# Storing expert results by token with an indirect write, instead of gathering them for each token

## What was changed

The row that is dispatched becomes 257 wide where it was 256: the last number is the place of its result, token number plus 1600 for a token's second expert (in the first stage the second expert's 1600 is added later, for rows behind the count of first choices). The unused rows of the table carry numbers beyond the 3200 results. Each result tile is then written straight to its places in a new table (by_token) by an indirect DMA of GpSimd, 128 rows at a time: four for an expert in the first stage, one for a tile in the second, and each batch waits for the one before to have landed. At the end of each stage SyncE and ScalarE's queue load the table back in eight plain transfers, a quarter for each of the two results; ScalarE multiplies the second results by their weights, VectorE adds the first and then the second, 1024 columns at once. The first stage's table is cleared beforehand by seven transfers. The diff's core:

```diff
+WIDE = (D + 1, D + 1)
+TOKENS = 2 * B * S
...
-    def scatter(self, pool, rows_in, some=(0, 1, 2, 3)):
-
-        for k, s in ((m // 2, m % 2) for m in some):
-            pool.indirect_dma_start(out=rows_in[:, :], in_=self.rows[0:S, s * D:(s + 1) * D], in_offset=None,
-                                    out_offset=bass.IndirectOffsetOnAxis(ap=self.scat[0:S, k, s:s + 1], axis=0)
-                                    ).then_inc(self.dispatched, 16)
+    def number(self, pool, j, k):
+
+        ids = self.rows[0:S, :].rearrange("p (s w) -> p s w", s=2)[:, :, D]
+        self.pool_own.link(pool, self.nc.gpsimd.tensor_scalar(ids, self.T["unique"][0:S, 0, :], float(2 * S * j + k * B * S), None,
+                                                              ALU.add))
+
+    def scatter(self, pool, rows_in, j):
+
+        for k in range(2):
+            if k and self.n:
+                pool.wait_ge(self.dispatched, 64 * j + 32)
+            if self.wide > D and (self.n or k == 0):
+                self.number(pool, j, k)
+            for s in range(2):
+                pool.indirect_dma_start(out=rows_in[:, :], in_=self.rows[0:S, s * self.wide:(s + 1) * self.wide], in_offset=None,
+                                        out_offset=bass.IndirectOffsetOnAxis(ap=self.scat[0:S, k, s:s + 1], axis=0)
+                                        ).then_inc(self.dispatched, 16)
...
 # first expert stage (n = 0)
-    def pool_gather(pool, stores):
-        ...
+    def load_back(eng, k):
+        for s in range(2):
+            eng.wait_ge(y_out[s], 64 * E // 2)
+        for q in range(Norm.GROUPS):
+            first = k * B * S + q * Norm.PER * S
+            eng.dma_start(back(k, q).rearrange("p (b d) -> p b d", d=D),
+                          Y[first:first + Norm.PER * S, :].rearrange("(b s) d -> s b d", s=S)).then_inc(back_in[q], 16)
+
+    def scale_second(act, q):
+        act.wait_ge(back_in[q], 32)
+        for b in range(Norm.PER):
+            o = back(1, q)[:, b * D:(b + 1) * D]
+            c = q * Norm.PER + b
+            ins = nc.scalar.activation(o, o, ACT.Identity, scale=weight[0:S, 1, c:c + 1])
+        ins.then_inc(scaled, 1)
+
     def combine(dve):
-        for b in range(B):
-            s = b % NG
-            dve.wait_ge(gathered[s], 32 * (b // NG + 1))
-            x = T["x"][0:S, b * D:(b + 1) * D]
-            own.link(dve, nc.vector.scalar_tensor_tensor(x, got[0][s][0:S, :], weight[0:S, 0, b:b + 1], x, ALU.mult, ALU.add))
-            nc.vector.scalar_tensor_tensor(x, got[1][s][0:S, :], weight[0:S, 1, b:b + 1], x, ALU.mult,
-                                           ALU.add).then_inc(added, 1)
-            if b % 4 == 3:
-
-                dve.wait_ge(added, b + 1)
-                norm.moments(dve, b // 4, T["x"])
-                norm.scales(dve, b // 4, b // 4, 1.0, LN_EPS, 0.0)
+        dve.wait_ge(weighed, 1)
+        for q in range(Norm.GROUPS):
+            dve.wait_ge(back_in[q], 32)
+            for b in range(q * Norm.PER, (q + 1) * Norm.PER):
+                x = T["x"][0:S, b * D:(b + 1) * D]
+                o = back(0, q)[:, (b % Norm.PER) * D:(b % Norm.PER + 1) * D]
+                ins = nc.vector.scalar_tensor_tensor(x, o, weight[0:S, 0, b:b + 1], x, ALU.mult, ALU.add)
+            last = own.mark(ins)
+            dve.wait_ge(scaled, q + 1)
+            dve.wait_ge(own.sem, last)
+            x = T["x"][0:S, q * QUARTER:(q + 1) * QUARTER]
+            nc.vector.tensor_tensor(x, x, back(1, q), ALU.add).then_inc(added, 1)
+            dve.wait_ge(added, q + 1)
+            norm.moments(dve, q, T["x"])
+            norm.scales(dve, q, q, 1.0, LN_EPS, 0.0)
...
+            def send_back(e):
+                i, s = e // 2, e % 2
+                pool.wait_ge(aimed, e + 1)
+                if e:
+
+                    pool.wait_ge(y_out[1 - s], 64 * ((e + 1) // 2))
+                for j in range(4):
+                    pool.wait_ge(y_ready.sem, y_ready.at(i, 4 * s + j + 1))
+                    pool.indirect_dma_start(out=Y[:, :], in_=ye[s][:, j, :], in_offset=None,
+                                            out_offset=bass.IndirectOffsetOnAxis(ap=aim[:, e, j:j + 1], axis=0)
+                                            ).then_inc(y_out[s], 16)
...
 # second expert stage (n = 1); load_back, scale_second and combine there are the same without the norm
+            def take_aim(t):
+                pool.wait_ge(rows_in[t % 2], 16 * (t // 2 + 1))
+                nc.gpsimd.tensor_copy(aim[:, t:t + 1], xe[t % 2][:, D:WIDTH]).then_inc(aimed, 1)
+
+            def send_back(t):
+                s = t % 2
+                pool.wait_ge(aimed, t + 1)
+                if t:
+
+                    pool.wait_ge(y_out[1 - s], 16 * ((t + 1) // 2))
+                pool.wait_ge(y_ready.sem, y_ready.at(t // 2, s + 1))
+                pool.indirect_dma_start(out=Y[:, :], in_=ye[s][:, :], in_offset=None,
+                                        out_offset=bass.IndirectOffsetOnAxis(ap=aim[:, t:t + 1], axis=0)).then_inc(y_out[s], 16)
...
+            take_aim(0)
+            take_aim(1)
+            for t in range(TILES):
+                if t + 2 < TILES:
+                    take_aim(t + 2)
+                send_back(t)
```

More of the change, by code:

```diff
@@ L121, in __init__ @@
         self.dev, self.rs, self.shift = sb("dev", [P, 2]), sb("rs", [P, 2]), sb("shift", [P, 2])
-        self.rows = sb("rows", [P, 2 * D])
+        self.wide = WIDE[n]
+        self.rows = sb("rows", [P, 2 * self.wide])
         self.rows_t = sb("rows_t", [P, DK * 2 * S])
@@ L224, in turn @@
                 c = (k * 2 + s) * S
-                ins = self.nc.tensor.transpose(bank[:, c:c + S], self.rows[0:S, s * D + k * P:s * D + (k + 1) * P],
+                ins = self.nc.tensor.transpose(bank[:, c:c + S], self.rows[0:S, s * self.wide + k * P:s * self.wide + (k + 1) * P],
                                                self.T["ident"][0:S, 0:S])
@@ L554, in rank_and_store @@
                 router.route(pool, i + part)
-                router.scatter(pool, D_["xs1"])
+                router.scatter(pool, D_["xs1"], i + part)
             router.credit_pool(pool)
@@ L1211, in steps @@
                             router.route(pool, i + unit[3])
-                            router.scatter(pool, D_["xs0"])
+                            router.scatter(pool, D_["xs0"], i + unit[3])
             router.credit_pool(pool)
@@ L1730, in experts_first @@
     ex, denom = sb("ex", [P, B, 2]), sb("denom", [P, B])
-    weight, valid, slot = (sb(k, [P, 2, B]) for k in ("weight", "valid", "slot"))
+    weight, valid = (sb(k, [P, 2, B]) for k in ("weight", "valid"))
     hot, ahead = sb("hot", [P, B, E]), sb("ahead", [P, B])
-    gath = sb("gath", [P, 2, B], U32)
-    NG = 4
-    got = [[sb(f"got{k}_{s}", [P, D]) for s in range(NG)] for k in range(2)]
+    place = sb("place", [P, 4])
+    second, aim = sb("second", [P, E, 4]), sb("aim", [P, E, 4], U32)
+    WIDTH = WIDE[0]
     ps = [ctx.enter_context(nc.psum_tensor(f"{nm}ps{k}", [P, 512], F32)) for k in range(8)]
     diff_ready, ex_ready = nc.alloc_semaphore(nm + "diff_ready"), nc.alloc_semaphore(nm + "ex_ready")
-    rows_ready = nc.alloc_semaphore(nm + "rows_ready")
-    stored = nc.alloc_semaphore(nm + "stored")
-    gathered = [nc.alloc_semaphore(f"{nm}gathered{s}") for s in range(NG)]
+    weighed, aimed = T["weighed"], nc.alloc_semaphore(nm + "aimed")
+    back_in, scaled = T["back_in"], T["scaled"]
     added = nc.alloc_semaphore(nm + "added")
-    own = Chain(nc, nm + "own")
+    own, pool_own = Chain(nc, nm + "own"), Chain(nc, nm + "pool_own")
     apart = T["apart"]
-    XS, YS = D_["xs0"], D_["ys0"]
+    XS, Y = D_["xs0"], D_["by_token0"]
     STRIDE = Router.STRIDE
@@ new lines, in experts_first, with back @@
+    norm = Norm(nc, T, nm, ctx, ps)
+    def back(k, q):
+        if k == 0:
+            return T["xn"][0:S, q * QUARTER:(q + 1) * QUARTER]
+        tile = T["w1_0"][q // 2][0:S, :, :].rearrange("p k f -> p (k f)")
+        return tile[:, q % 2 * QUARTER:(q % 2 + 1) * QUARTER]
+    def load_back(eng, k):
[5 more added lines that the diff above has]
+                          Y[first:first + Norm.PER * S, :].rearrange("(b s) d -> s b d", s=S)).then_inc(back_in[q], 16)
@@ L1801, in experts_first @@
     w1, w2 = T["w1_0"], T["w2_0"]
     NF = F0 // P
-    xe = [sb(f"xe{s}", [P, 4, D]) for s in range(2)]
+    xe = [sb(f"xe{s}", [P, 4, WIDTH]) for s in range(2)]
     xt = [sb(f"xt{k}", [P, DK, SLOTS], F32R) for k in range(2)]
@@ L1809, in experts_first @@
     ht = [sb(f"ht{k}", [P, NF, SLOTS], F32R) for k in range(2)]
-    ye = sb("ye", [P, 4, D])
+    ye = [sb(f"ye{s}", [P, 4, D]) for s in range(2)]
     rows_in = [nc.alloc_semaphore(f"{nm}rows_in{s}") for s in range(2)]
@@ L1881, in _, with upper_weights @@
                 load_rows(s, s)
-            for s in range(2):
-                sp.sem_inc(y_out[s], 16)
             experts(sp, step)
-            for s in range(2):
```

(136 more changed lines are left out.)

80 lines of the change are left out of this document (28 added, 52 removed).

## What the kernel has to compute

```python
# first layer: T = 1600 tokens, cap = 500
top_v, top_i = jax.lax.top_k(xt @ w_g, 2)
exp_batches = jnp.einsum('tec,td->ecd', sec_mask, xt)
h = jax.nn.gelu(jnp.einsum('ecd,edf->ecf', exp_batches, c_fc), approximate=False)
exp_out = jnp.einsum('ecf,efd->ecd', h, c_proj)
out = cb_weight.reshape(T, 8 * cap) @ exp_out.reshape(8 * cap, 256)
...
# second layer
top_vals, top_idx = jax.lax.top_k(probs, 2)
hmid = jax.nn.gelu(jnp.einsum('th,ehd->etd', xr, W1) + b1[:, None, :])
y = jnp.einsum('etd,edo->eto', hmid, W2) + b2[:, None, :]
out = jnp.einsum('te,eto->to', gates, y)
...
x = x + jnp.tanh(g_xattn[0]) * attention_0(layernorm(x), ctx)
x = x + jnp.tanh(g_ffn[0]) * experts_0(layernorm(x))
x = x + jnp.tanh(g_xattn[1]) * attention_1(layernorm(x), ctx)
x = x + jnp.tanh(g_ffn[1]) * experts_1(layernorm(x))
```

## The kernel as it stood

| | before |
|---|---|
| time, median of 3 | 1609.89 us (1609.64 to 1610.91) |
| profiled execution, its own time | 1613.79 us |
| its span | 1612.0 us |
| TensorE matmul busy | 1314.5 us (82%) |
| VectorE busy | 879.0 us (55%) |
| ScalarE busy | 800.7 us (50%) |
| GpSimd busy | 410.6 us (25%) |
| mean granted TensorE clock | 0.925 of full |

### Its profile

One profiled execution on the slowest core, in us unless ns is written; L12 is line 12 of the kernel. 1 busy time (PEld: TensorE's weight loads), 2 busy tenths in 40 slices (PEclk: granted clock), 3 DMA queues, 4 the chain that ended last, 5 costly groups with the idle time before them and its releaser, 6 DMA issues. The chain is left out here.

```text
span 1612.0 us, 36347 instructions
## 1 busy us (share of the span) xinstructions
PE 1314.5 (82%) x10688; PEld 1042.5 (65%) x10689; DVE 879.0 (55%) x2927; ACT 800.7 (50%) x2195; POOL 410.6 (25%) x711
## 2 busy tenths in 40 slices
PE   2799999998199998049999999999999998369960
PEld 2566666666188888037777777778787876246640
DVE  3466676666244544536666666666676767122223
ACT  3577777777154543135555555555564656023320
POOL 2335554454301010720011212121212111300016
PEclk9899999999599999569999999999999999679985
DMA  5912222210233420220000000000000015112213
GB/s 122 416 64 88 90 88 84 87 50 19 79 131 144 156 104 26 73 93 11 11 12 11 22 11 22 11 22 11 22 10 22 1 37 222 61 37 64 65 58 108
DMA packets 47373, 111.35 MB, mean 69 GB/s; under 512 B 10828, under 2 KB 31500, under 8 KB 43468
## 3 DMA queue, kind: packets, MB, share of 16 engines
q1 hardware_dynamic: 37188, 96.25, 17.0%
q0 software_dynamic: 8192, 13.15, 2.9%
q10 hardware_dynamic: 1872, 0.68, 0.3%
HBM read 70.37 MB, written 43.84 MB: 71 GB/s over the span
## 5 line engine op out<-in xcount | busy, mean ns | idle before, releaser
L759 ACT ACTIVATE b_prob<-b_prob,b_low 100x361 f32<-100x361 f32 x256 | 154.9, 605 | 99.9 <-DVE b_low L871 99.9
L608 PE MATMUL b_ps_p<-b_context_part,b_wk_part 128*128 128x362 f32 x768 | 158.2, 343 | 0.0
L767 ACT COPY b_prob_t<-b_ps_t 128x300 f32<-128x300 f32 x256 | 103.5, 404 | 104.9 <-PE b_ps_t L672 102.4
L1414 ACT ACTIVATE a_prob<-a_prob,a_low 100x361 f32<-100x361 f32 x256 | 153.3, 601 | 4.4 <-DVE a_low L1548 4.4
L614 PE MATMUL b_ps_p<-b_wv_part,b_context_part 128*128 128x512 f32 (+1 forms) x576 | 151.4, 405 | 0.0
L871 DVE CUSTOM_DVE_ANT_0 b_prob<-b_ps_s,b_mask_bias 100x361 f32<-100x361 f32 x256 | 121.2, 530 | 36.7 <-PE b_ps_s L662 21.4
L1548 DVE CUSTOM_DVE_ANT_0 a_prob<-a_ps_s,a_mask_bias 100x361 f32<-100x361 f32 x256 | 121.4, 531 | 35.1 <-PE a_ps_s L1315 31.8
L672 PE MATMUL b_ps_t<-ident,b_prob 100*128 100x100 f32 x768 | 119.0, 264 | 24.6 <-ACT b_prob_t L767 24.1
L1422 ACT COPY a_prob_t<-a_ps_t 128x300 f32<-128x300 f32 x256 | 97.5, 407 | 82.7 <-PE a_ps_t L1325 81.5
L608 PEld LDWEIGHTS b_ps_p<-b_context_part,b_wk_part 128*128 128x128 f32 x768 | 125.2, 190 | 0.2 <-issue 0.2
L672 PEld LDWEIGHTS b_ps_t<-ident,b_prob 100*128 100x128 f32 x768 | 79.0, 143 | 69.4 <-issue 53.1
(11 more groups left out here) (295 smaller groups left out, 2634.6 us busy)
## 6 DMA issues: line engine op xcount, KB each, us to landing
rows_in<-zero SPq DMA_DIRECT2D x44, 512.0 KB, 4.9
w<-in_c_fc SPq DMA_DIRECT2D x8, 1024.0 KB, 6.1
w<-in_c_proj SPq DMA_DIRECT2D x8, 1024.0 KB, 4.9
a_context<-in_ctx SPq DMA_DIRECT2D x16, 361.0 KB, 3.5
b_context<-in_ctx SPq DMA_DIRECT2D x16, 361.0 KB
rows_in<-rows_in SPq DMA_DIRECT2D x8, 512.0 KB, 4.1
f_xe<-rows_in SPq DMA_DIRECT2D x8, 512.0 KB, 3.3
rows_out<-f_ye SPq DMA_DIRECT2D x8, 512.0 KB, 2.6
```

The lines of the kernel that those rows point to most:

```text
L608: ins = nc.tensor.matmul(bank[:, 0:LN2], w_parts["k"][a][:, k, t * P:(t + 1) * P], cx_parts[s][b][:, k, :], start=m == 0, stop=m == DK * l ...
L759: nc.scalar.activation(prob[0:S, k, 0:L], prob[0:S, k, 0:L], ACT.Exp, bias=low[0:S, k:k + 1], scale=-1.0, accum_out=total[0:S, k:k + 1]).t ...
L1414: nc.scalar.activation(prob[0:S, k, 0:L], prob[0:S, k, 0:L], ACT.Exp, bias=low[0:S, k:k + 1], scale=-1.0, accum_out=total[0:S, r:r + 1]).t ...
```

## Measured

New time over old: 0.9875, so faster.

The changed kernel took 1590.2 us (median of 4 runs, 1587.8 to 1594.7) beside 1610.4 us for the kernel before: a ratio of 0.9875, 95% interval 0.9849 to 0.9901, so 20 us or 1.2% faster. Run once more with the experiments it took 1594.5 us beside 1609.8, a ratio of 0.9890 (0.9863 to 0.9917). The forecast was 1585 us, with a range of 1570 to 1603.

A forecast was written before the change was run, and what follows sets the result against it. It took gathers behind both expert stages, with GpSimd held 1.32 us each, as the removable bound. Terms -25 - 12 + 6 + 4 + 2 = -25 took 1609.9 to 1585 us, 8 in 10 between 1570 and 1603.

The forecast's parts named there:

- the gains forecast: Plain loads in place of gathers: 25 us saved at the end, 12 us behind stage one.
- the losses forecast: Second-stage scatters 6 us, second attention's last dispatch 4 us, wider rows and one more write in the first dispatch 2 us.
- the count for the end: After the second expert stage, from 1562: scatter 2 us later, loads 2 + 12, adds 3, output 4; near 1586.
- the last dispatch: Second attention stage: numbers written twice, wait for first two scatters, 2.7 + 0.6, nearly 4 us before any tile loads.
- The main cause: Behind both expert stages: eight plain loads of 3.28 MB replace 32 gathers, each holding GpSimd for 1.32 us.
- The waits for buffers: In the old gathers, buffers make a pair wait for earlier adds; no separate size given.
- Behind the first expert stage: Loads, then adds, scales and norm shared by VectorE and ScalarE: 5 + 28 instead of 45, saving 12 us.
- At the end: After the second expert stage: plain loads at about 280 GB/s take 12 us; ending near 1586, saving 25 us.
- The last scatter: End of the second expert stage: it lands 2 us later than the old store.
- The pitch of the second stage's tiles: Each scatter waits for the one before: 4.3 us a tile against TensorE's 4.10, costing 32 x 0.2 = 6 us.
- The first attention stage: Wider rows and one more write in the first dispatch cost 2 us.
- The strongest way to slower: Second-stage scatters beside row loads make the chain 5.5 us a tile, 45 us lost, ending near 1624; slower overall 0.07.

## Afterwards

### Why the prediction was right, and which terms were not

The forecast was 25 us faster, in a range from 7 to 40; the medians say 20, the profiled spans 19.2. The mechanism of the gain was right, plain loads in place of gathers. That the sum came so near is in part luck: the gains forecast, 25 and 12 us, were 20.4 and 17.0, one too high and one too low, so their total of 37 met 37.4; the losses forecast, 12 us together, were 18.2. Two workings also don't give the terms that went into the sum: the count for the end, from 1562 us on, comes to 1585, which against a span of 1612 is 27 us and not 25; and the last dispatch, 2.7 + 0.6, is 3.3 us and not 4. Point by point:

**The main cause.** Bringing the results back by eight plain loads in place of 32 gathers by GpSimd is the gain: the two stretches behind the expert stages were 37.4 us shorter. Before, a gather held GpSimd for 1.32 us, so the 32 of them took 42 us at least. The waits for buffers, which I had named too, were 2.1 us in both stages. With the gathers alone put back, into the new table and with no buffers to wait for, the kernel took 1643.7 us where the one before took 1614.1, and the two stretches were 49.7 us longer than with the plain loads. The Trainium skill, page "DMA: Bandwidth & Descriptors", section "SWDGE vs HWDGE vs iDMA", says that GpSimd computes descriptors in software and that for SyncE and ScalarE dedicated hardware emits them; the traces agree, with a median of 0.40 to 0.51 us for the issue of a 400 KB plain load against 1.0 us busy, 1.32 apart, for 100 KB gathered.

**Behind the first expert stage** I forecast 12 us gained; it was 17.0 (56.5 to 39.5). Most of the difference is a comparison of unlike stretches. I set 5 us for the first loads and four quarters of sums, scales and norm at 7 us, together 33, against the 45 us up to 691.0 us. But in the kernel before, the last quarter's norm came only after that, and VectorE was done with it at 694.2: 47.8 us from the first gather. In the changed kernel the same takes 31.7 us from the first load (654.8 to 686.5), near the 33. The other 0.9 us lie between the last result and the first gather or load. The quarters follow each other after 7.4, 5.8 and 5.8 us.

**At the end** I forecast 25 us gained; it was 20.4. The term that was mis-sized is the loads: I scaled 99 GB/s at a DMA share of 0.35 to 280 GB/s at full share and priced 2 + 12 us for 3.28 MB; from the first issue to the last landing they took 19.0 us (1566.71 to 1585.67), 173 GB/s. The last quarter's adds in 3 us and the output in 4 were as forecast. The last scatter, forecast to land 2 us later than the old store, was 3.6 us later (5.8 us behind the start of the last result where the store had landed after 2.2). The rate at full share was about right: with the output's first pieces 190 GB/s moved in these 19 us at a share of 0.63, which scales to 300. What failed is that the share would reach 1, though two queues were loaded at once:

```profile
q1 hardware_dynamic: 2277, 2.28, 34.7%
q10 hardware_dynamic: 1640, 1.64, 26.7%
```

These are the two queues from 1566 to 1587 us, with packets, MB and share of 16 engines; some of the output is in the first. The packets are of 1 KB. The counts point to the reason. Four loads of 400 rows make 1600 packets of 1 KB; the 40 left in the second queue are packets of 4 bytes, 10 for each load. Beside that, the loads of a tile's 128 rows end in 16 such packets each (576 packets in SyncE's queue for four of them, from 1440 to 1460 us). And from 1570 to 1585 us the trace has 10 to 12 packets in flight for 93% of the time, where the clears of the start have 16 or more (52 to 66 us). So it seems that a transfer of 100 partitions uses 10 of the 16 engines, a share of 0.625, near the 0.63 measured. No run loaded them in another form, so this is argued and not shown. The Trainium skill, same page, section "Issuing engines are not separate DMA queues", says that queues of several engines run on the same 16 DMA engines and save only the time of issuing; no run here split one queue from two.

**The batched sums** gained nothing: with the sums put back on VectorE alone both stretches kept their length, 39.5 and 31.1 us against 39.5 and 32.0. At the end VectorE has time while the loads arrive. Behind the first stage it has not: there ScalarE's help saves 0.4 us a quarter (5.8 against 6.2), and the 1.28 us table load that it puts off takes this back in the first quarter (7.4 against 6.2).

**The pitch of the second stage's tiles** is where the size was near and the mechanism wrong, so the term was met by luck. I forecast 6 us, from a chain of scatters each waiting for the one before, 4.3 us a link. From its first to its last result the stage lost 9.0 us (122.7 to 131.7); its first result came 1.9 us sooner after the first load, which is why the whole piece lost 7.1. But the scatters at the end of the stage, where nothing else holds them, follow each other in 3.14 us (GpSimd's timeline of the changed kernel):

```profile
1557.95 0.98 POOL L2292 DMA_INDIRECT by_token<-f_ye,f_aim  x1 [2.61 <-DVE f_ye L2437]
...
1561.10 0.97 POOL L2292 DMA_INDIRECT by_token<-f_ye,f_aim  x1 [2.17 <-DMA by_token<-f_ye,f_aim]
...
1564.24 0.96 POOL L2292 DMA_INDIRECT by_token<-f_ye,f_aim  x1 [2.17 <-DMA by_token<-f_ye,f_aim]
```

So my step "1.32 on GpSimd, 2.7 to land, some 0.3 for more rows" was too dear by 1.2 us, and the scatters would have fitted into 4.10. What bound was a ring over two tiles that the change closed: the load of new rows waits until their buffer's places are copied, and the copy stands on GpSimd behind a scatter, which waits for a tile's result, which waits for rows. It turns in 8.85 us. With the places copied one tile earlier, and the scatters as they were, the pitch went back to 4.10 us, first to last result to 122.9, and the kernel took 1582.8 us where the one before took 1614.1, a ratio of 0.9806 against 0.9875.

**The first attention stage** is the term I missed: 2 us forecast, for wider rows and one more write in the dispatch, 9.3 measured. The clears of the new table I had put at nothing, without a reason. Seven clears of 512 KB joined a burst at the start that already filled the DMA engines (a share of 0.97 from 35 to 60 us in the kernel before, at 373 GB/s). SyncE's timeline of the changed kernel:

```profile
51.55 18.76 SPq L2526 DMA_DIRECT2D by_token<-zero  x7
...
74.35 0.64 SPq L1152 DMA_DIRECT2D a_context<-in_ctx  x1
```

This third context was issued at 58.31 us before. The first use of its mask, on GpSimd, came at 78.66 us before and comes at 89.57 now, 10.9 us later, near the 9.3 us that the stage lost. The seven clears are 3.67 MB, which at the 393 GB/s of that time (60 to 80 us) is 9.3 us, an estimate. With the clears spread over the stage it came at 83.34 and the stage lost 3.7 us; with all clears in the burst and only GpSimd's wait for them moved, it came at 91.25, TensorE stood 15.61 us for that load instead of 10.9 for GpSimd, and the kernel took 1592.8 us beside 1594.5 for the changed kernel, no difference. So the loss is the traffic ahead of that load. Why 3.7 us stayed with the clears spread is open. The sixteen clears of wider rows were still in the burst, and 18.31 MB moved from 34 to 84 us where 18.99 had; but with the same wider rows the two profiles of the changed kernel have 18.93 and 18.49 MB, so the rate says little.

**The last dispatch** of the second attention stage: nearly 4 us forecast. GpSimd's scatters there start over 6.27 us (1395.31 to 1401.58) where they started over 4.02 (1403.56 to 1407.58), 2.25 us more; the whole piece grew by 1.8. The wait for the first two took 2.0 us of GpSimd's time, since their landing had begun while it still issued.

**The strongest way to slower** that I gave, scatters of 5.5 us, did not happen: beside the row loads they took 2.4 us to land, less than the 2.7 of the dispatch before.

### What to carry to other kernels

Count the indirect transfers that stand between two stages, times what one holds their engine, here 1.3 us: where the order is known when the rows are made, sending the place along and scattering under the compute turns a serial tail into a few plain loads. Price such a load by the share of the DMA engines that its like has reached, not by a full share, and compare stretches that end at the same event. Look then for what the change puts in front of others: a buffer whose release now waits on an engine with a second task can close a ring (here 8.85 us for two tiles, 8.8 us in all, gone when one copy was moved ahead), and clears that join a full burst push back the loads behind them. A wait that the profile names may be only the first of two for the same transfers: before moving it, look at when the next load lands.

### What the runs showed that I had not expected

- A scatter of 128 rows of 1 KB cost GpSimd 0.98 us and landed in 2.4 us; a gather of 100 such rows cost 1.01 and landed in 2.9; a scatter of 100 rows in the dispatch cost 0.99 to 1.01 and landed in 2.7 to 2.8. More rows did not cost more here.
- In the second stage GpSimd starts a scatter 0.8 us after VectorE has written the tile (results at 1468.59 for 0.42 us, scatter at 1469.81). In the first stage it was 0.3 us (results at 651.59 for 0.42 us, scatter at 652.29). In the trace the second stage's wait, for two semaphores, is an instruction of its own, passed at 1469.06; the first stage's, for one, is part of the scatter. Whether this makes the difference was not tried. From VectorE to ScalarE it was 0.04 us (behind stage one, written at 685.65, read from 685.69).
- The second attention stage moved by 7.4 us between two kernels that differ only in the sums behind the expert stages (530.2 and 537.6 us from its first to its last context load); the kernel before has 530.1, the changed one profiled again 530.8. A difference of that size in the total is no evidence for an edit unless the piece that was edited shows it.
